# A graph-attention and mixture-of-experts kernel: tokens routed, computed and joined in three waves instead of one pass

## The diff under test

Blocks 0 to 2 are wave 0, blocks 3 to 5 wave 1, block 6 wave 2. Each wave has its own regions, lists and expert outputs. Only wave 0 is routed ahead of the tiles. Blocks 3 to 5 are routed between the tiles of wave 0, block 6 between those of wave 1, each in 13 stages of one tile, the blocks five tiles apart. The nodes of wave 0 are picked and added between later tiles of wave 1, those of wave 1 between tiles of wave 2 (the last few, with wave 2, behind the last tile). Each expert region of each wave is rounded up to whole tiles: 26 + 26 + 12 = 64 tiles. The tile loop is written out in full, where it was a hardware loop except at its ends. The sum of a block is made in place in `acc`, its normalisation is done on ScalarE, running counts come from one scan, and the banks for xt, h1 and h2 are single instead of double.

```diff
+WAVES = ((0, 3), (3, 6), (6, 7))
+WAVE_TILES = [(2 * (b1 - b0) * BN + EXPERTS * (TT - 1)) // TT for b0, b1 in WAVES]
+LAST_STAGE, SPACING, PICKS = 12, 5, 4
+def first_tile_of(b):
+    w = WAVE_OF[b]
+    return TILES_AT[w - 1] + 1 + SPACING * (b - WAVES[w][0])
+def joined_at(n):
+    w = WAVE_OF[n // BW]
+    if w + 1 == len(WAVES):
+        return NT
+    wait = 12 if w == 0 else 3
+    return min(NT, TILES_AT[w + 1] + wait + (n - WAVES[w][0] * BW) // 2)
...
 # SyncE
+            def load_tile(j):
+                w = max(w for w in range(len(WAVES)) if TILES_AT[w] <= j)
+                if j == TILES_AT[w]:
+                    open_wave(w)       # waits for the wave's lists, its fills and all its scatters
+                row = sp.value_load(start_list[0:1, j:j + 1], min_val=SLOTS_AT[w], max_val=SLOTS_AT[w + 1] - TT)
+                if j >= 2:
+                    sp.wait_ge(xt_ps, j - 1)
...
 # GpSimd
+            for b in range(NB):
+                scatter_rows(b)
+            for w, (b0, b1) in enumerate(WAVES):
+                pool.wait_ge(picks_set, w + 1)
+                pool.wait_ge(expert_out, 16 * TILES_AT[w + 1])
+                for n in range(b0 * BW, b1 * BW):
+                    pick_rows(n)
...
 # ScalarE
+            def norm_act(b):
+                act.wait_ge(p3_rstd, 2 * b + 2)
+                if b >= 2:
+                    act.wait_ge(scattered[b % 2], (b // 2) * (32 * BW))
+                for t in range(BW):
+                    act.activation(yn[b % 2][:, t * DIM:(t + 1) * DIM], token_row(b * BW + t), ACT.Identity,
+                                   bias=shift3[b % 2][:, t:t + 1], scale=rstd[b % 2][:, t:t + 1]).then_inc(p3_yn, 1)
...
 # TensorE
-            iterate_tiles(pe, -2, NT + 1, pe_tile)
+            for k in range(-2, NT + 1):
+                for b, s in stages(k):
+                    if s == 5:
+                        turn_pe(b, (0, 1))
+                    if s == 6:
+                        turn_pe(b, (2, 3))
+                    if s == 7:
+                        router_pe(b)
+                    if s == 8:
+                        logits_pe(b)
+                    if s == 10:
+                        rank_pe(b)
...
 # VectorE
+            for k in range(-2, NT + 1):
+                if k + 2 < NT:
+                    if k + 2 in TILES_AT:
+                        dve.wait_ge(lists_set, TILES_AT.index(k + 2) + 1)
+                    take_weights(k + 2, w1_now, ew1, h1_ps, w1_set)
+                if 0 <= k + 1 < NT:
+                    take_weights(k + 1, w2_now, ew2, h2_ps, w2_set)
+                for b, s in stages(k):
...                              # sums 0, statistics 1 and 2, rstd 3, logits 8, top two 9, places 10, lists 11, picks 12
+                for n in range(NW):
+                    if joined_at(n) == k and k < NT:
+                        join_dve(n)
+                if 0 <= k - 1:
...                              # adds the last bias of tile k - 1
+            for n in range(NW):
+                if joined_at(n) == NT:
+                    join_dve(n)
```

More of the change, by code:

```diff
@@ L49, with stages, stored_at @@
 TT = 256
[L50 to L53, removed]
+WAVES = ((0, 3), (3, 6), (6, 7))
+WAVE_OF = [w for w, (b0, b1) in enumerate(WAVES) for b in range(b0, b1)]
+REGIONS = [(b1 - b0) * BN + TT for b0, b1 in WAVES]
+SLOTS_AT = [EXPERTS * sum(REGIONS[:w]) for w in range(len(WAVES) + 1)]
+WAVE_TILES = [(2 * (b1 - b0) * BN + EXPERTS * (TT - 1)) // TT for b0, b1 in WAVES]
+TILES_AT = [sum(WAVE_TILES[:w]) for w in range(len(WAVES) + 1)]
+NT = TILES_AT[-1]
+LAST_STAGE, SPACING, PICKS = 12, 5, 4
+def first_tile_of(b):
+    w = WAVE_OF[b]
+    return TILES_AT[w - 1] + 1 + SPACING * (b - WAVES[w][0])
+def stages(k):
+    return [(b, k - first_tile_of(b)) for b in range(WAVES[0][1], NB) if 0 <= k - first_tile_of(b) <= LAST_STAGE]
+def joined_at(n):
[4 more added lines that the diff above has]
+    return min(NT, TILES_AT[w + 1] + wait + (n - WAVES[w][0] * BW) // 2)
+def stored_at(b):
+    return min(NT, joined_at(b * BW + BW - 1) + 2)
 def order_edges(nc, block, ctx, src, dst, src_pad, dst_pad, arena, pads, pads_set, edges_copied, bank, load_first_x):
@@ L407, in gnn_moe_program @@
-        row_count, region_base, both, pos_e, pos_f, hit = late((BW + 1) * EXPERTS), late(EXPERTS), late(42), late(42), late(2 * BW), late(42)
-        tile_no, tile_end, tile_n, tile_e, tile_first, tile_hit = late(NT), late(EXPERTS), late(EXPERTS), late(NT), late(NT), late(NT * EXPERTS)
-        tiles_i, expert_list, start_list, fill_list = (late(n).bitcast(i32) for n in (EXPERTS, NT, NT, EXPERTS))
+        later, ones3 = late(P), late(P)
+        picked = [late(2 * DIM) for _ in range(PICKS)]
@@ new lines, in gnn_moe_program @@
+        xg, xt, h1t, h2t, og = ([late(2 * TT) for _ in (0, 1)] for _ in range(5))
+        pos_all, gate_all = late(NW * 2), late(NW * 2)
+        pos_int, picked_at = late(NW * 2).bitcast(i32), late(NW * 2).bitcast(i32)
+        carry, running, not_first = (late(EXPERTS * (BW + 1)).rearrange("p (e t) -> p e t", e=EXPERTS) for _ in range(3))
+        both, pos_e, hit = late(42), late(42), late(84)
+        region_base = [late(EXPERTS) for _ in WAVES]
+        tile_end, tile_n, tiles_i = late(EXPERTS), late(EXPERTS), late(EXPERTS).bitcast(i32)
@@ L410, in gnn_moe_program @@
+        fill_list = [late(EXPERTS).bitcast(i32) for _ in WAVES]
+        tile_no, tile_e, tile_first = late(max(WAVE_TILES)), late(max(WAVE_TILES)), late(max(WAVE_TILES))
+        beyond, shift, total = late(max(WAVE_TILES) * (EXPERTS - 1)), late(NW * 2), late(NW * 2)
+        expert_list, start_list = late(NT).bitcast(i32), late(NT).bitcast(i32)
         xblk = [column_data[:, i * BW * DIM:(i + 1) * BW * DIM] for i in (0, 1)]
+        w1_now, w2_now = ([column_data[:, 2 * BW * DIM + (2 * n + i) * 512:2 * BW * DIM + (2 * n + i + 1) * 512] for i in (0, 1)] for n in range(2))
@@ L416, in gnn_moe_program @@
         rstd = [sb(f"rstd{i}", BW) for i in (0, 1)]
+        shift3 = [sb(f"shift3_{i}", BW) for i in (0, 1)]
         rsum28 = sb("rsum28", BW * HEADS)
@@ L482, in gnn_moe_program @@
         block = ctx.enter_context(nc.Block())
[L485 to L502, removed]
         @block.sync
@@ L583, in _ @@
             sp.wait_ge(cols_set, STEPS)
[L584 to L587, removed]
+            for b in range(WAVES[0][1] + 2):
+                if b >= 2:
+                    sp.wait_ge(sums_set, b - 1)
                 load_x(sp, b, xblk[b % 2], xblk_in[b % 2])
[L591 to L616, removed]
@@ L618, in _ @@
-            iterate_tiles(sp, -4, NT, sp_tile)
-            for b in range(NB):
[L621 to L626, removed]
@@ L627, in _, with open_wave @@
-            for par in range(2):
-                sp.wait_ge(stored[par], 32 * ((NB + 1 - par) // 2))
+            def open_wave(w):
+                if w == 0:
+                    sp.wait_ge(moe_consts, 6 + len(WAVES))
+                sp.wait_ge(lists_set, w + 1)
+                for e in range(EXPERTS):
+                    at = SLOTS_AT[w] + e * REGIONS[w]
+                    row = sp.value_load(fill_list[w][0:1, e:e + 1], min_val=at, max_val=at + REGIONS[w] - TT)
+                    sp.dma_start(slot_rows[bass.ds(row, TT), :].rearrange("(p s) d -> p (s d)", s=2), zeros).then_inc(filled, 16)
+                sp.wait_ge(filled, 16 * EXPERTS * (w + 1))
+                for par in (0, 1):
+                    sp.wait_ge(scattered[par], 16 * 2 * BW * ((WAVES[w][1] + 1 - par) // 2))
@@ new lines, in store_tile, with store_block @@
+            def store_tile(j):
+                sp.wait_ge(og_set, j + 1)
+                if j >= 1:
+                    sp.wait_ge(expert_out, 16 * j)
+                w = max(w for w in range(len(WAVES)) if TILES_AT[w] <= j)
+                n = j - TILES_AT[w]
+                sp.dma_start(expert_rows[w][n * TT:(n + 1) * TT, :].rearrange("(p s) d -> p (s d)", s=2), og[j % 2]).then_inc(expert_out, 16)
+            def store_block(b):
+                sp.wait_ge(joined, (b + 1) * BW)
+                last = P if b < NB - 1 else LAST_ROWS
+                sp.dma_start(out[b * BN:b * BN + (BW - 1) * P, :].rearrange("(t p) d -> p t d", p=P), token_rows(b)[:, 0:BW - 1, :]).then_inc(stored, 16)
+                sp.dma_start(out[b * BN + (BW - 1) * P:b * BN + (BW - 1) * P + last, :], token_row(b * BW + BW - 1)[0:last, :]).then_inc(stored, 16)
@@ new lines, in _ @@
+            for k in range(-4, NT):
+                for b in range(WAVES[0][1] + 2, NB):
+                    if first_tile_of(b - 2) + 3 == k:
+                        sp.wait_ge(sums_set, b - 1)
+                        load_x(sp, b, xblk[b % 2], xblk_in[b % 2])
+                for b in range(NB):
+                    if stored_at(b) == k:
+                        store_block(b)
+                if k + 4 < NT:
+                    load_tile(k + 4)
+                if k >= 0:
+                    store_tile(k)
@@ L677, in _ @@
```

(213 more changed lines are left out.)

386 lines of the change are left out of this document (147 added, 239 removed).

## What the kernel has to compute

```python
x = x + gnn(layernorm(x), edge_index)           # 4 heads of 64, softmax over each node's incoming edges
f = layernorm(x)
p = softmax(relu(f @ router_w1 + router_b1) @ router_w2 + router_b2)
top_w, top_i = top_k(p, 2)
gate = softmax(top_w)
h1 = relu(f @ expert_w1[e] + expert_b1[e])      # 256 -> 256, six experts
h2 = relu(h1 @ expert_w2[e] + expert_b2[e])
y  = h2 @ expert_w3[e] + expert_b3[e]
x = x + sum over the two chosen e of gate * y
```

## Where the time went without the edit

| | |
|---|---|
| median of 3 runs | 2904.88 us (2904.74 to 2908.42) |
| profiled execution: time, span | 2906.7 us, 2904.9 us |
| PE, DVE, ACT, POOL busy | 73%, 59%, 33%, 63% of the span |
| picks of expert rows (L700), POOL | x98, 102.0 us busy, 1041 ns each |
| scatters of rows (L688), POOL | x56 and x42, 1143 and 1098 ns each |
| last pick issued, last adding begins, last store issued | 2889.59, 2892.36, 2898.44 us |

### Profiler output for the unedited kernel

How to read it: one execution, slowest core, us unless ns; L and a number is a source line. 1 busy time by engine, 2 the same in 40 slices (tenths; PEclk the granted TensorE clock), 3 DMA queues, 4 the chain that set the end, 5 groups by cost and what they waited for, 6 DMA issues and landing times. The chain is left out here.

```text
span 2904.9 us, 65385 instructions
## 1 busy us (share of the span) xinstructions
PE 2125.1 (73%) x16788; PEld 1610.1 (55%) x16789; DVE 1714.0 (59%) x5391; ACT 959.9 (33%) x2976; POOL 1827.9 (63%) x1790
## 2 busy tenths in 40 slices
PE   5467777777778778888878888888886445999900
PEld 4345555555556556666656666666664334888700
DVE  5545556556666666666767677768787773222223
ACT  3322223333333333333333334334443332333300
POOL 0277777777777777777777777777773562000076
PEclk9767788878888888888999899989998567999955
DMA  4653333333333333333333333333333223222244
GB/s 154 167 171 104 102 103 104 103 103 104 103 104 102 103 103 103 103 103 102 102 103 101 103 103 101 101 103 103 102 103 90 94 92 107 88 89 87 83 134 131
DMA packets 160994, 309.67 MB, mean 107 GB/s; under 512 B 41504, under 2 KB 89342, under 8 KB 160896
## 3 DMA queue, kind: packets, MB, share of 16 engines
q0 software_dynamic: 84960, 235.58, 29.9%
q1 hardware_dynamic: 64256, 69.35, 7.5%
q10 hardware_dynamic: 11712, 4.01, 0.5%
HBM read 263.10 MB, written 47.31 MB: 107 GB/s over the span
## 5 line engine op out<-in xcount | busy, mean ns | idle before, releaser
L664 POOL DMA_INDIRECT arena<-node_rows,column_data x1568 | 1607.6, 1025 | 569.5 <-issue 477.1
L1003 PE MATMUL bank<-arena 128*128 128x260 f32 x3904 | 1093.1, 430 | 1.1 <-DVE arena L1369 1.1
L1003 PEld LDWEIGHTS bank<-arena 128*128 128x128 f32 x3904 | 812.1, 217 | 211.0 <-DVE arena L1369 83.9
L1369 DVE SCALAR_TENSOR_TENSOR arena<-wexp,arena 128x512 f32<-128x512 f32 x976 | 668.3, 687 | 0.4 <-issue 0.4
L1336 DVE TENSOR_TENSOR_SCAN scan_ring<-flag_ring,bank 32x128 f32<-32x128 f32 x244 | 99.4, 408 | 570.8 <-PE bank L1051 566.0
L1324 DVE TENSOR_TENSOR arena<-iota_b,col_ring 128x512 f32<-128x512 bf16 x488 | 326.5, 669 | 14.9 <-ACT col_ring L772 14.9
L700 POOL DMA_INDIRECT arena<-expert_rows,arena x98 | 102.0, 1041 | 359.6 <-DMA expert_rows<-arena 330.0
L821 ACT ACTIVATE arena<-bank 128x1024 bf16<-128x1024 bf16 x244 | 249.7, 1023 | 216.4 <-PE bank L1025 216.4
L814 ACT ACTIVATE acc<-acc,keep x976 | 260.6, 338 | 181.1 <-DVE acc L1404 106.5
L785 ACT ACTIVATE score_ring<-arena 128x32 f32 x244 | 63.0, 258 | 703.5 <-SPq L566 604.8
L1025 PE MATMUL bank<-ident_b,arena 128*128 128x128 bf16 x1952 | 218.1, 243 | 85.7 <-DVE arena L1324 80.4
(11 more groups left out here) (238 smaller groups left out, 2062.8 us busy)
## 6 DMA issues: line engine op xcount, KB each, us to landing
arena<-node_rows,column_data POOLq DMA_INDIRECT x1568
arena<-slot_rows SPq DMA_DIRECT2D x54, 256.0 KB, 2.6
expert_rows<-arena SPq DMA_DIRECT2D x54, 256.0 KB, 2.0
node_rows<-acc SPq DMA_DIRECT2D x7, 910.0 KB, 10.3
arena<-in_x SPq DMA_DIRECT2D x7, 768.0 KB, 4.8
column_data<-in_x SPq DMA_DIRECT2D x7, 768.0 KB
out_dram<-arena SPq DMA_DIRECT2D x7, 768.0 KB, 4.0
ew<-in_L_ffn_expert_w SPq DMA_DIRECT2D x18, 256.0 KB
```

The lines of the kernel that those rows point to most:

```text
L664: pool.indirect_dma_start(raw(g % SLOTS)[:, j * ROW:(j + 1) * ROW], None, node_rows, bass.IndirectOffsetOnAxis(ap=idx_tab[:, g * TILES + j ...
L1003: last = pe.matmul(bank[6 + v % 2][:, 0:ROW], onehot32(v)[:, j * P:(j + 1) * P], weighted(v)[:, j * ROW:(j + 1) * ROW], start=(j == 0), st ...
L1369: dve.scalar_tensor_tensor(parts[:, q, 0:HEAD_DIM], weight[:, q, :].to_broadcast([P, 2 * HEADS, HEAD_DIM]), CAP, rows[:, q, 0:HEAD_DIM], A ...
```

## A guess before measuring

Three successive stages were each bound differently: routing by VectorE's chain of small operations, tiles by TensorE, joining by 98 indirect picks. Sum: 2905 - 101 - 120 + 40 + 28 + 22 = 2774 us, range 2745 to 2815.

## Timing with the edit

Change in run time: -3.1%.

The changed kernel takes 2815.68 us (median of 4 runs, 2812.38 to 2817.47) against 2904.81 us: a ratio of 0.9689, with a 95% interval of 0.9673 to 0.9706, so 89 us less. Forecast were 2774 us, in a range of 2745 to 2815: the measured time is 42 us above the forecast and 0.7 us above the upper end of the range.

A forecast was written before the change was run, and what follows sets the result against it.

The forecast's parts named there:

- Routing, forecast -101 us: Ahead of the tiles: only three blocks stay, four at 24.2 us go (97 us), some 4 us more from a shorter VectorE chain.
- Joining, forecast -120 us: Behind the last tile: of 151 us some 31 stay, for 14 picks of seven token tiles, two stores and a landing.
- More tiles, forecast +40 us: Expert tiles: 64 written-out tiles at 5.6 us, 358 us, instead of 54 at 5.9 us, 319 us.
- Routing products on TensorE, forecast +28 us: Among the tiles: routing products of four blocks no longer hidden, some 7 us per block at full clock.
- Stalls, forecast +22 us: Among the tiles: VectorE or SyncE, each in order, waits at the wave boundary and the first join; +22 us together.
- two waits: At the wave boundary for the last block's 14 scatters; at the first join for picks queued behind block 6's scatters.
- The strongest way to the other side: Tiles: stalls drop TensorE's clock to 0.57, tiles take about twice as long, some 3100 us; slower by over 0.2% had 0.04.

## Review

### Why the prediction was right in direction, and missed by 42 us in the stalls

**Main cause of the outcome.** The kernel is 89 us faster since two stages in which TensorE was mostly idle were shortened: routing ahead of the tiles from 209.0 to 103.7 us, and joining behind them from 151.9 to 34.7 us, 222 us together. Four of the seven blocks are now routed, and 83 of the 98 picks issued, while tiles are computed. The tile stage gave 132 us of that back, 317.7 to 449.7 us. Not all is due to the waves: with all blocks in one wave and the rest of the change kept, the kernel still ran at 0.9857 of its time before, so the other parts (among them the written-out tiles, the shorter routing chain and a joining that adds each node by itself) are worth some 42 us and the waves some 49. By stage of that run: routing -15, tiles -10, joining -13 us; which edit brings which share was not tried apart. The measured time lies just above the upper end of the forecast range, so the range was too narrow on that side.

**Routing, forecast -101 us: -105.** The forecast took four blocks off at 24.2 us each, 97 us, and 4 us for a shorter VectorE chain in the others. With all blocks in one wave and the rest of the change kept a block took 22.2 us instead of 24.2, so the shorter chain is there.

**Joining, forecast -120 us: -117.** The forecast left only the picks of seven token tiles behind the tiles. It was so: behind the last product stand the store, the picks of seven token tiles and the last additions, 34.7 us, where 31 were forecast.

**More tiles, forecast +40 us: about +42.** The forecast was 64 tiles in place of 54, all at the pace that the few written-out tiles had before. In an undisturbed place they do run at (2726.69 - 2721.07) = 5.62 us each, or 360 us against 317.7.

**Routing products on TensorE, forecast +28 us: +30.** The forecast added the products that route four blocks to TensorE's own time. In the tile stage the turning, router, logit and rank products took 7.5 + 12.7 + 6.5 + 3.3 = 30.0 us for four blocks.

**Stalls, forecast +22 us: about +60, and this is the step that failed.** The stage of 449.7 us less 360 and 30 leaves 60 us. The prediction named two waits, VectorE's at the first join and SyncE's at the wave boundary for the last 14 scatters. The first was the right wait, priced too low. The second was not the one that ended last at either boundary: there SyncE's own six fills of zeros held the load, and at wave 1 also VectorE's lists ahead of them, and both were left out. In the trace TensorE stops for 17.95 us at the first join, 11.04 us where wave 1 opens and 8.42 us where wave 2 opens. These are 37 of the 60 us. The rest is some 10 us of short waits for loads, and 12 us of TensorE at the lower clock and of the start of the stage.

- *The first join* was priced as if only VectorE had to wait. It stands for 13.13 us for a pick that GpSimd issues behind 14 scatters, SyncE meanwhile stands at a store, and the tile load behind that store comes late. With the join three tiles later the stop vanished and the kernel gained 0.0064 of its time before, about 19 us (13.7 us of tile stage in the profiled execution): shown.
- *Opening wave 2* was missed. The last of its scatters was issued some 75 us before the fills, but SyncE issued the six fills of zeros in one go, in 6.2 us, waited 2 us for their landing, and loaded nothing meanwhile. With all six moved to an earlier tile the stop moved with them (9.44 us), and the tile stage became 2.9 us longer. With one fill per tile, begun at that same earlier tile, no stop of over 2.63 us was left there, and the tile stage became 9.7 us shorter (ratio 0.9660 instead of 0.9689). Shown for these two places: their bunching costs, not their bytes.
- *Opening wave 1* has two things in a row: VectorE computes the wave's lists for 5.5 us before the bias that SyncE's store waits for, and behind that store stand the six fills and their landing. The last scatter was issued at 2501.40, before the last fill, and the load went at 2506.05 when the last fill had landed; the scatters were at most close behind. With the routing two tiles earlier the stop fell from 11.04 to 6.86 us, and with the fills also split in two groups to 4.52 us. What the lists and what the scatters cost was not tried apart.

With the routing earlier, the join later and the fills spread, all in one run, the kernel ran at 0.9601 instead of 0.9689, about 26 us less. So some 26 of the 60 us of stalls are shown to be these stops and what comes with them; the rest, short waits for loads, the lower clock and the start of the stage, was not taken apart further and stays open.

**The clock.** The strongest way to the other side was that TensorE would be so idle that the tiles ran at the clock of the routing stage. It did not come: the tile stage has a mean granted clock of 0.95. Of its two levels, 0.50 (1.2 GHz) and 1.00 (2.4 GHz), it has the lower one in short stretches: in the later part of the three long stops and over the first products behind them, in the first 6.6 us of the stage, and once more around 2411 us, where TensorE had been busy for only 1.75 of the 4 us from 2406 us on. Behind the three stops sixteen products took 4.95 to 5.08 us instead of 3.46. The stretch around 2411 us, the first of the stops, the products behind it and the next ones:

```profile
2411.00:2412.00 1.00, 1.00 (x4) 0.82 (x3) 0.90 (x4) 1.00 (x3) 0.75 (x1) 0.50 0.06 16
...
2500.00:2508.90 8.90, 0.00 (x0) 0.00 (x0) 2.48 (x8) 0.00 (x0) 1.92 (x2) 0.66 0.63 232
2508.90:2515.00 6.10, 6.08 (x21) 5.22 (x22) 0.00 (x0) 1.44 (x3) 0.00 (x0) 0.66 0.15 46
2515.00:2520.00 5.00, 5.00 (x27) 4.41 (x26) 1.55 (x3) 2.28 (x5) 0.00 (x0) 1.00 0.17 59
```

The third number from the end is the granted clock. The 0.66 over the stop and over the products behind it is a mean of both levels, and then follows 1.00. The Trainium skill, page "TensorE: Matmul & The Clock Gate", section "What's actually happening", says that the gate goes by how busy the engine was of late, with levels of 1.2 and 2.4 GHz. The trace agrees. Behind each of the three stops these sixteen products took 1.5 to 1.6 us longer.

### What to carry to other kernels

When work is put between the tiles of a pipeline that is bound by one engine, price the pipeline's own gain and loss by the rows first (here the terms for stages, tiles and products came out within 5 us each), and then walk every queue that runs in order, SyncE's too, at each place where a new wait is added: a wait of one engine there is passed on to the next load. Issue helper transfers one per tile, not six at once, let no long computation stand ahead of the step that a store waits for, and put a consumer as many tiles behind its producer as the producer's queue needs.

### What the runs showed of the hardware that had not been expected

SyncE needed 5.8 to 7.1 us to issue six transfers of zeros whose DRAM row it first reads into a register, about 1.0 to 1.2 us each, though the single issue shows as 0.34 us. GpSimd's indirect transfers of 128 rows mostly stood 1.25 to 1.27 us apart, so that 14 of them held its queue for 17.9 us (2596.99 to 2614.89), longer than three tiles of 5.62 us.
